# Four weight buffers, transposes moved between the heads, and w1 in chunks of two, in a gated-linear-attention and MoE layer

## The diff under test

The v and g projections take their weights through four buffers in turn in place of two; the two new ones are the first two quarters of `ogbuf`, and both go by the one named buffer `bogf`. In the scan, the 16 transposes and two evacuations at the end of a piece become four transposes and one evacuation for each head, through pU alone; they are put into the program ahead of the first matmul of the head that follows (after the last head, ahead of the output projection). In the MoE, w1 comes in chunks of 512 KB, two column blocks each, through two buffers in the place where four of the five 256 KB buffers lay.

```diff
--- before.py
+++ after.py
@@ -390,11 +390,15 @@
                 writes=[bb])
             return dst, bb
 
+        wvg_pool = [[wvg[:, 0:2048], wvg[:, 2048:4096]]]
+        bwvg_pool = [[bwvg[0], bwvg[1]]]
+
         def stream_wvg_chunk(dram4, ci, kt, m):
-            bsel = wvg_ctr[0] % 2
+            pool = wvg_pool[0]
+            bsel = wvg_ctr[0] % len(pool)
             wvg_ctr[0] += 1
-            dst = wvg_half[bsel]
-            bb = bwvg[bsel]
+            dst = pool[bsel]
+            bb = bwvg_pool[0][bsel]
             G(lambda e: e.dma_start(
                 out=dst[:, :].rearrange("p (kt m) -> p kt m", kt=kt),
                 in_=dram4[ci]),
@@ -530,6 +534,9 @@
                         op=ALU.mult),
                         reads=[kpb, bemb[j]], writes=[bk[d]])
             vg_pool = [(p2, pb["p2"]), (p3, pb["p3"]), (p0, pb["p0"]), (p1, pb["p1"])]
+            wvg_pool[0] = [wvg[:, 0:2048], wvg[:, 2048:4096],
+                           ogbuf[:, 0:2048], ogbuf[:, 2048:4096]]
+            bwvg_pool[0] = [bwvg[0], bwvg[1], bogf, bogf]
             for half, wdram_, dstbuf, dstb, actf in (
                     (0, wvT_d, vslab, bv, None), (1, wgT_d, gslab, bgt, AF.Silu)):
                 for nv in range(8):
@@ -554,11 +561,16 @@
                                   out=dstbuf[:, t4 * 2048 + nv * 256: t4 * 2048 + (nv + 1) * 256],
                                   in_=pbk[:, 0:256], func=actf),
                                 reads=[pbf], writes=[dstb])
+            wvg_pool[0] = [wvg[:, 0:2048], wvg[:, 2048:4096]]
+            bwvg_pool[0] = [bwvg[0], bwvg[1]]
+            pend_tr = []
             for t4 in range(4):
                 tau = s * 4 + t4
                 vt = vslab[:, t4 * 2048: (t4 + 1) * 2048]
                 gt = gslab[:, t4 * 2048: (t4 + 1) * 2048]
                 for h in range(NH):
+                    while pend_tr:
+                        pend_tr.pop(0)()
                     qcols = [(2 * h + j) * 512 + t4 * 128 for j in (0, 1)]
                     if tau > 0:
                         for j in (0, 1):
@@ -629,18 +641,24 @@
                         out=gt[:, h * 512:(h + 1) * 512], in0=scratch[:, :],
                         in1=gt[:, h * 512:(h + 1) * 512], op=ALU.mult),
                         reads=[bscr, bgt], writes=[bgt])
-                for cc in range(16):
-                    pp, ppb = (pT, pb["pT"]) if cc < 8 else (pU, pb["pU"])
-                    T(lambda e, cc=cc, pp=pp, gt=gt: e.transpose(
-                        pp[:, (cc % 8) * 128:(cc % 8 + 1) * 128],
-                        gt[:, cc * 128:(cc + 1) * 128], identb),
-                        reads=[bgt, buf("consb")], writes=[ppb])
-                for half, pp, ppb in ((0, pT, pb["pT"]), (1, pU, pb["pU"])):
-                    V(lambda e, half=half, t4=t4, pp=pp: e.tensor_copy(
-                        out=ogbuf[:, :].rearrange("p (c m) -> p c m", m=512)
-                        [:, half * 8:(half + 1) * 8, t4 * 128:(t4 + 1) * 128],
-                        in_=pp[:, :].rearrange("p (c m) -> p c m", m=128)),
-                        reads=[ppb], writes=[bogf])
+
+                    def emit_og_transposes(h=h, t4=t4, gt=gt):
+                        pp, ppb = pU, pb["pU"]
+                        for ci in range(4):
+                            cc = h * 4 + ci
+                            T(lambda e, cc=cc, ci=ci, pp=pp, gt=gt: e.transpose(
+                                pp[:, ci * 128:(ci + 1) * 128],
+                                gt[:, cc * 128:(cc + 1) * 128], identb),
+                                reads=[bgt, buf("consb")], writes=[ppb])
+                        V(lambda e, h=h, t4=t4, pp=pp: e.tensor_copy(
+                            out=ogbuf[:, :].rearrange("p (c m) -> p c m", m=512)
+                            [:, h * 4:(h + 1) * 4, t4 * 128:(t4 + 1) * 128],
+                            in_=pp[:, 0:512].rearrange("p (c m) -> p c m", m=128)),
+                            reads=[ppb], writes=[bogf])
+                    pend_tr.append(emit_og_transposes)
+
+            while pend_tr:
+                pend_tr.pop(0)()
             for m in range(8):
                 for kh in (0, 1):
                     wb, wbb = stream_lhsT_chunk(woutT_d[m], kh)
@@ -658,10 +676,10 @@
                     reads=[pb["p0"], buf("modc"), bxT[s]], writes=[bxT[s]])
 
         sch.barrier()
-        wm_pool[0] = [wm[:, 0:1024],
-                      vslab[:, 4096:5120], vslab[:, 5120:6144],
-                      vslab[:, 6144:7168], vslab[:, 7168:8192]]
-        bwm_pool[0] = [bwm[0], buf("wmf0"), buf("wmf1"), buf("wmf2"), buf("wmf3")]
+        w1big = [vslab[:, 4096:6144], vslab[:, 6144:8192]]
+        bw1big = [buf("wmf0"), buf("wmf1")]
+        wm_pool[0] = [wm[:, 0:1024]]
+        bwm_pool[0] = [bwm[0]]
 
         SY(lambda e: e.dma_start(out=selmat, in_=selmat_d), writes=[buf("selmat")],
            deps=())
@@ -748,27 +766,35 @@
                     V(lambda e, sl=sl: e.tensor_copy(out=gate_bc[:, sl * 512:(sl + 1) * 512],
                                                      in_=p4[:, :]),
                       reads=[pb["p4"]], writes=[bgbc])
-                for m in range(16):
-                    wb, wbb = stream_lhsT_chunk(w1_d, e_i * 16 + m)
-                    for k in range(8):
+                for m2 in range(8):
+                    bsel = m2 % 2
+                    wb, wbb = w1big[bsel], bw1big[bsel]
+                    G(lambda e, e_i=e_i, m2=m2, wb=wb: e.dma_start(
+                        out=wb.rearrange("p (mm kt m) -> p mm kt m", mm=2, kt=8),
+                        in_=w1_d[e_i * 16 + m2 * 2: e_i * 16 + m2 * 2 + 2]
+                        .rearrange("mm p kt m -> p mm kt m")),
+                        writes=[wbb])
+                    for mi in range(2):
+                        m = m2 * 2 + mi
+                        for k in range(8):
+                            for n2 in range(2):
+                                pbk, pbf = w1_pool[(m % 2) * 2 + n2]
+                                T(lambda e, k=k, n2=n2, mi=mi, wb=wb, pbk=pbk: e.matmul(
+                                    pbk[:, :], wb[:, mi * 1024 + k * 128: mi * 1024 + (k + 1) * 128],
+                                    hbuf[:, k * 1024 + n2 * 512: k * 1024 + n2 * 512 + 512],
+                                    start=(k == 0), stop=(k == 7)),
+                                    reads=[wbb, bh], writes=[pbf])
                         for n2 in range(2):
                             pbk, pbf = w1_pool[(m % 2) * 2 + n2]
-                            T(lambda e, k=k, n2=n2, wb=wb, pbk=pbk: e.matmul(
-                                pbk[:, :], wb[:, k * 128:(k + 1) * 128],
-                                hbuf[:, k * 1024 + n2 * 512: k * 1024 + n2 * 512 + 512],
-                                start=(k == 0), stop=(k == 7)),
-                                reads=[wbb, bh], writes=[pbf])
-                    for n2 in range(2):
-                        pbk, pbf = w1_pool[(m % 2) * 2 + n2]
-                        C(lambda e, m=m, n2=n2, pbk=pbk: e.activation(
-                            out=bigbuf[:, m * 1024 + n2 * 512: m * 1024 + (n2 + 1) * 512],
-                            in_=pbk[:, :], func=AF.Gelu),
-                            reads=[pbf], writes=[buf("he")])
-                    V(lambda e, m=m: e.tensor_tensor(
-                        out=bigbuf[:, m * 1024: (m + 1) * 1024],
-                        in0=bigbuf[:, m * 1024: (m + 1) * 1024],
-                        in1=gate_bc[:, 0:1024], op=ALU.mult),
-                        reads=[buf("he"), bgbc], writes=[buf("he")])
+                            C(lambda e, m=m, n2=n2, pbk=pbk: e.activation(
+                                out=bigbuf[:, m * 1024 + n2 * 512: m * 1024 + (n2 + 1) * 512],
+                                in_=pbk[:, :], func=AF.Gelu),
+                                reads=[pbf], writes=[buf("he")])
+                        V(lambda e, m=m: e.tensor_tensor(
+                            out=bigbuf[:, m * 1024: (m + 1) * 1024],
+                            in0=bigbuf[:, m * 1024: (m + 1) * 1024],
+                            in1=gate_bc[:, 0:1024], op=ALU.mult),
+                            reads=[buf("he"), bgbc], writes=[buf("he")])
                 for md in range(8):
                     wb, wbb = stream_wvg_chunk(w2_d[e_i], md, 16, 128)
                     for k in range(16):
```

## What the kernel has to compute

```python
# x [8, 2048, 1024]; 4 heads, 256 query and key channels and 512 value channels a head
h = layernorm(x) * (1 + ca) + sa                      # ca, sa, ga, ... from silu(c) @ wmod
q, k, v = split(h @ Wq.T), split(h @ Wk.T), split(h @ Wv.T)
g = log_sigmoid(h @ Wgk1.T @ Wgk2.T + bgk2) / 32
# S_t = diag(exp(g_t)) S_{t-1} + k_t v_t^T ;  o_t = q_t^T S_t / 16
o = gla_fused_chunk(q, k, v, g)
o = o * rsqrt(mean(o * o, -1) + 1e-5) * rms_w
x = x + ga * ((o * silu(h @ Wg.T)) @ Wout.T)
h = layernorm(x) * (1 + cb) + sb
gate = top2_of_8(softmax(h @ router_w.T))
for e in range(8):                                    # every expert on every token
    x = x + gb * gate[:, e:e + 1] * (gelu(h @ w1[:, e]) @ w2[e])
```

## Where the time went without the edit

| what | value |
|---|---|
| time of the fastest run | 3735.35 us |
| time of the profiled execution | 3740.28 us |
| its span on the slowest core | 3738.7 us (cores 3683.5 to 3738.7 us) |
| PE busy | 2670.1 us, 71% of the span |
| DVE busy | 1034.2 us, 28% |
| ACT busy | 687.0 us, 18% |
| chain that ended last, by engine | PE 64%, DVE 13%, DMA 10%, issue 7%, ACT 4% |
| granted TensorE clock, by core | 0.846 to 0.854 |

### One profiled run, no edit

One profiled execution on the slowest core, in us unless ns is written; L12 is line 12 of the kernel. 1 busy time (PEld: TensorE's weight loads), 2 busy tenths in 40 slices (PEclk: granted clock), 3 DMA queues, 4 the chain that ended last, 5 costly groups with the idle time before them and its releaser, 6 DMA issues.

```text
span 3738.7 us, 37408 instructions; the slowest of 8 cores (3683.5 to 3738.7 us)
## 1 busy us (share of the span) xinstructions
PE 2670.1 (71%) x12923; PEld 1250.7 (33%) x12923; DVE 1034.2 (28%) x1929; ACT 687.0 (18%) x1136; POOL 312.2 (8%) x591
## 2 busy tenths in 40 slices
PE   1572467336733673355999999999749999999997
PEld 0251125112511261112444444444214444444443
DVE  0314431443144324443121221122431122221221
ACT  0311131113121311122112211122121221112210
POOL 0110011001100110000010110101001011010110
PEclk9795588558855895577999999999869999999999
DMA  9460046004600460022344443434204445344444
GB/s 208 66 105 0 13 65 103 0 7 65 103 7 2 61 111 8 4 42 43 62 77 65 73 82 64 78 61 74 48 14 77 65 72 85 63 76 65 68 79 136
DMA packets 86413, 233.53 MB, mean 62 GB/s; under 512 B 9899, under 2 KB 10284, under 8 KB 84054
## 3 DMA queue, kind: packets, MB, share of 16 engines
q0 software_dynamic: 84448, 214.10, 35.2%
q1 hardware_dynamic: 1782, 17.03, 1.2%
HBM read 436.76 MB, written 8.39 MB: 119 GB/s over the span
## 4 chain that ended last, share of the span: by engine, by line
PE 64%; DVE 13%; DMA 10%; issue 7%; ACT 4%; DVEq 1%; ACTq 0%; POOL 0%; POOLq 0%
PE p L756 24%; PE p L777 22%; PE p L540 4%; PE p L649 3%; DMA wvg<-WvTt 3%; DMA bigbuf<-wmod 3%; DMA wvg<-WgTt 2%; DVE S L608 2%; PE p L463 2%; DMA wvg<-w2t 2%; PE p L565 2%; DVE scratch L624 1%; DVE redc L617 1%; ACT scratch L615 1%; DVE scratch L444 1%
## 5 line engine op out<-in xcount | busy, mean ns | idle before, releaser
L777 PE MATMUL p<-bigbuf,wvg 128*128 128x512 bf16 x4096 | 896.4, 381 | 46.1 <-DVE bigbuf L767 35.5
L756 PE MATMUL p<-hbuf,vslab 128*128 128x512 bf16 x3280 | 730.2, 384 | 0.0
L777 PEld LDWEIGHTS p<-bigbuf,wvg 128*128 128x128 bf16 x4096 | 400.9, 98 | 541.6 <-issue 72.6
L763 ACT ACTIVATE bigbuf<-p 128x512 bf16<-128x512 f32 x512 | 306.0, 598 | 1442.3 <-PE p L756 1403.5
L756 PEld LDWEIGHTS p<-hbuf,vslab 128*128 128x128 bf16 x3280 | 322.9, 99 | 396.6 <-issue 19.9
L786 DVE SCALAR_TENSOR_TENSOR xTsb<-p,modc,xTsb 128x512 f32<-128x512 f32 x256 | 180.4, 746 | 750.8 <-PE p L777 750.8
L767 DVE TENSOR_TENSOR bigbuf<-bigbuf,vslab 128x1024 bf16<-128x1024 bf16 x256 | 177.3, 693 | 741.6 <-ACT bigbuf L763 741.6
L540 PE MATMUL p<-wvg,hbuf 128*128 128x256 bf16 x2048 | 257.1, 291 | 91.8 <-DMA wvg<-WgTt 48.5
L540 PEld LDWEIGHTS p<-wvg,hbuf 128*128 128x128 bf16 x2048 | 210.8, 104 | 138.9 <-issue 102.7
L565 PE MATMUL p<-S_bf,bigbuf 128*128 128x512 bf16 x120 | 60.0, 602 | 250.7 <-DVE scratch L624 250.7
L756 PE MATMUL p<-hbuf,wm 128*128 128x512 bf16 x816 | 186.2, 382 | 0.0
(11 more groups left out here) (131 smaller groups left out, 1593.4 us busy)
## 6 DMA issues: line engine op xcount, KB each, us to landing
wvg<-w2t POOLq DMA_DIRECT2D x128, 512.0 KB, 5.6
vslab<-w1t POOLq DMA_DIRECT2D x205, 256.0 KB, 4.1
wvg<-WvTt POOLq DMA_DIRECT2D x32, 512.0 KB, 6.2
wvg<-WgTt POOLq DMA_DIRECT2D x32, 512.0 KB, 5.6
hbuf<-WoutTt POOLq DMA_DIRECT2D x51, 256.0 KB, 4.8
wm<-w1t POOLq DMA_DIRECT2D x51, 256.0 KB, 4.1
bigbuf<-wmod POOLq DMA_DIRECT2D x8, 1536.0 KB, 16.6
y<-xTsb SPq DMA_DIRECT2D x1, 8192.0 KB, 21.3
```

Of the source, the lines that this page charges most:

```text
L756: T(lambda e, k=k, n2=n2, wb=wb, pbk=pbk: e.matmul(pbk[:, :], wb[:, k * 128:(k + 1) * 128], hbuf[:, k * 1024 + n2 * 512: k * 1024 + n2 * 5 ...
L763: C(lambda e, m=m, n2=n2, pbk=pbk: e.activation(out=bigbuf[:, m * 1024 + n2 * 512: m * 1024 + (n2 + 1) * 512], in_=pbk[:, :], func=AF.Gelu ...
L777: T(lambda e, k=k, n2=n2, wb=wb, pbk=pbk: e.matmul(pbk[:, :], wb[:, k * 128:(k + 1) * 128], bigbuf[:, k * 1024 + n2 * 512: k * 1024 + n2 * ...
```

## Expected

The prediction took the MoE half to be bound by TensorE. It summed 3740 + 28 (scan) + 20 (v and g) + 7 (w1) to about 3795 us and predicted 3790 us, with a range of 3740 to 3840 us.

## On the chip

Run time went up by 2.2%.

The changed kernel is slower: the ratio of its runs to those of the kernel before is 1.0222, with a 95% interval of 1.0196 to 1.0248. The runs compared lie at 3812.05 to 3828.02 us against 3728.86 to 3745.61 us, and their means are 3820.7 and 3737.7 us, 83 us apart. In the other runs some cores had a lower granted clock for long, so the medians of all (3926.8 and 3805.87 us) say nothing on the change, and two more executions of the changed kernel, at 3810.81 and 3861.43 us, are not in the ratio. The profiled execution took 3828.02 us, with a span of 3826.4 us on core 1, the slowest.

The account below looks back on a forecast made before the run.

Parts of the forecast that it names:

- within 2%: Whole kernel: time within 2% of the kernel before, chance 0.70; slower by over 2% had 0.26, faster by over 2% 0.04.
- a gain in the scan that was not there: Scan, ends of the 16 pieces: some 10 us of evacuations would go away, besides 39 us of waits and transposes.
- The scan, +28 us forecast: Scan: transposes ahead of each head's first matmul add 0.80 + 0.41 us 64 times, 77 us, less 39 and some 10 us.
- some 10 us of evacuations: Scan: time of the old evacuations at the ends of pieces, counted as going away, some 10 us.
- The v and g projections, +20 us forecast: v and g weight fetches: the shared name exposes about 7 us once in four chunks, 112 us against 91 before.
- w1, +7 us forecast: MoE, w1 matmuls: about 7 us of new waits with 512 KB chunks, where there was no idle time before.
- w2's waits for data as a model: MoE: w2, fetched through two buffers of 512 KB, waits little for data; w1 would do likewise, about 7 us.
- The way to the other side: v and g and scan: longer fetch lead hides most of 90.8 us, transposes fit TensorE's idle time; about 3675 us.

## Afterwards

### Why the prediction was right in direction and too small

The change is slower because each of its three parts makes TensorE wait, and the largest of the three is the transposes in the scan, which make a head take 11.52 us in place of 10.30. The transposes alone made the kernel 1.0099 times as long (37 us of the 83), the four weight buffers alone 1.0055 (20.6 us), w1 in chunks of 512 KB alone 1.0052 (19 us). Their product is 1.0207, against 1.0222 for the whole with an interval from 1.0196, so no effect of the parts on one another is seen.

The prediction said 3790 us, 50 us over its base of 3740 us; the time grew by 83 us. It held "within 2%" for the likeliest case; the ratio came out 0.2% beyond that, and its interval begins just inside. The three mechanisms were as told, but all three terms were too small: 28, 20 and 7 us were added up, and the stages grew by 38.8, 35.2 and 14.8 us on the mean of the cores, with 7.6 us more in a stage to which the prediction gave nothing. The steps that failed were a gain in the scan that was not there, matmuls after a wait that were priced at their old length, and w1's and w2's stages.

- **The scan, +28 us forecast, 38.8 us measured as the mean of the cores.** The prediction said that transposes ahead of each head's first matmul bring the wait for the last gating multiplication (line 628) to all 64 heads, and that a head grows from 10.30 by 1.21 us. That held: the heads take 11.52 us. (Its 0.81 us for eight transposes is the time from the first group's start, 694.94 us, to the second's, 695.75 us; the row itself shows 1.01 us, in which the two groups overlap.) The term that failed was the gain: it took off 39 us for the waits and transposes that go away at the ends of the pieces, which held (78 less 39 is the 39 us that was measured), and "some 10 us of evacuations" on top, which did not exist. The old evacuations ran on VectorE while TensorE was already in the next head, and the heads after them took 10.18 us on the mean of all cores (9.41 to 10.71) against 10.30. With the same transposes placed after the state matmuls of the next head, the head took 10.30 us and the kernel 0.9902 times its time, so place alone turns 37 us lost into some 36 us won.

- **The v and g projections, +20 us forecast, 35.2 us measured (25 to 31 us against the other runs that left this stage as it was).** The prediction said that the shared name of the two new buffers lets the fourth chunk's fetch start only when the third chunk's matmuls are done, with 16 waits of 7 us, 112 us. The trace has 16 waits of 104.9 us on the profiled core, so the mechanism and its size were right. The step that failed was to price the waits and leave the matmuls at their old length. After a wait of 6.89 us the granted clock was 0.50 (1.2 GHz), and the 32 matmuls took 6.46 us in place of 3.66. As the mean of the eight cores the waits grew from 82.2 to 104.9 us and the time in which TensorE was busy with these matmuls from 249.3 to 261.3 us: 23 and 12 us, which is the growth of the stages. That the name is the cause was shown directly: with a name for each of the two buffers the stages fell from 362.1 to 224.0 us and the kernel took 3625.06 us, 0.9697 of its time before.

- **w1, +7 us forecast, 14.8 us in w1 and 7.6 us in w2 measured.** The prediction took w2's waits for data as a model for two buffers of 512 KB; the rows that it names do not show them, but on the profiled core of the kernel before they are 7.0 us (4.6 us on the mean of the cores). The step that failed was this model: w1's waits for late chunks came to 11.0 us on the mean of the cores, 7.0 us that the profile puts down to fetches and 4.0 us that it puts down to Gelu, though in each of them the chunk had landed 0.24 to 0.42 us before the matmul. On the profiled core they are 7.0 and 8.8 us, so that the first number agrees with the forecast is luck. With w1 changed alone the mean idle time ahead of its matmuls was 11.9 us, nearly all of the growth of that stage; with four buffers of 256 KB in the same space there was none. For w2, whose code is the same, the prediction had no term. Its idle time did not grow, but its matmuls were busy for 898.5 us against 890.9: TensorE had its low clock (0.50) there for 20.8 us a core against 6.2, and half of the 14.6 us between them is the growth. Why the clock fell more often is not shown; with w1 changed alone it did so too.

- **The way to the other side** that the prediction named, a fall to about 3675 us if the longer lead hid the waits and the transposes went into idle time, is not what was built, and it was priced too low: with the names alone mended, and the transposes as they were before, the kernel took 3625.06 us, since the matmuls as well as the waits became shorter (TensorE was busy for 224.4 us in place of 249.3 us).

### What to carry to other kernels

A buffer pool has at most as many buffers as it has names that the scheduler can wait on. Two halves under one name can be worse than one buffer, because the fetch into one half waits for the use of the other and has no lead left, and in a queue that keeps order this wait also holds up the fetches for the free buffers: here four buffers with three names took 362.1 us where two with two names took 327.8 us, and four with four names 224.0 us. On an engine in program order, put small deferred work behind the operations that the next critical wait needs, where the engine idles anyway, and not ahead of them. Price a wait of TensorE with the slow matmuls that come after it (here 12 us for 23 us of added waits), do not trust the name of a releaser before you have seen when the fetch landed, and count the lead of a fetch in time (pieces ahead times the time of a piece), which a coarser cut of the same memory shortens.

### What the runs showed of the hardware

- With four independent buffers, fetches came in at 158 GB/s with a DMA share of 1.03 and TensorE waited only at the starts of the four stages (3.8 us in all on the profiled core), though the median landing of the fetches rose: 7.0 to 10.0 us against 5.6 to 6.2 us before. The four v and g stages took 223.6 to 224.6 us on all eight cores, where they had taken 308.2 to 343.6 us. I had expected 240 to 290 us.
- w2's matmuls ran more often at the low clock when only w1's fetches were changed. In the kernel before, the clock was at 0.50 within 3 us of the start of 15 of the 128 w2 stages (16 on each of eight cores); in the changed kernel of 48, with w1 alone changed of 43, and in the other runs of 11 to 17. The pause ahead of these stages is the same 2.22 us in both kernels. The first 3 us of two such stages, before and after (the stretch and its length, then busy us and instructions of PE, PEld, DVE, ACT and POOL, then granted clock, DMA share and GB/s):

```profile
2021.60:2024.60 3.00, 2.98 (x14) 1.39 (x15) 0.00 (x0) 0.00 (x0) 0.00 (x0) 1.00 0.00 0
2565.80:2568.80 3.00, 2.94 (x9) 1.13 (x10) 0.00 (x0) 0.00 (x0) 0.00 (x0) 0.66 0.00 0
```

Why the clock falls after some of these pauses and not after others stays open.
